# Second position terms in a bank of their own, and five smaller moves, in a fused recurrent layer on eight cores

## The diff under test

- The second position terms (p = 3 and p = 7) get the bank `ps_ff[1]` instead of `ps_pd`. On TensorE `value_sums(3)` and `value_sums(7)` now stand right after the keys, ahead of `project_summed`, and don't wait for the reading of the term before. ScalarE's `outer_scaled` for them moves: p = 3 stands ahead of `whole(5)`, p = 7 behind the weights of part 5.
- The threshold of the ternary weights uses `ps_ff[0]`, and both signs wait for it and for the reading of term 3.
- The lag products of tile 3 move from c = 1 to c = 2.
- `down((0, 1))` moves from the end of c = 4 into c = 5, behind `value_sums(7)`; the copy `copy_h(1)` moves ahead of the trigonometry of that chunk and `copy_h(3)` ahead of the position term.
- `wo` is loaded in two transfers.
- VectorE sums cosine and sine rows of the last odd steps, and TensorE projects one row where it projected two.
- The reciprocal `q` moves from GpSimd (a power) to VectorE.

`y` is computed by two additions in both kernels.

```diff
+LAGS_AT = {1: (1, 2), 2: (3,)}
+SECOND_TERMS = tuple(p for blocks in POSITION_AT for p in blocks[1:])
...
-        ps_sums = ps_pd.rearrange("p (a j l) -> p a j l", a=2, j=2)
+        ps_sums = [(ps_ff[1] if c in SECOND_TERMS else ps_pd).rearrange("p (a j l) -> p a j l", a=2, j=2) for c in range(CB)]
...
-            sp.dma_start(wo[:, :, :], w_o.rearrange("(a p) m -> p a m", p=P)).then_inc(s_wo, 16)
+            for n in range(2):
+                blocks = slice(n * CB // 2, (n + 1) * CB // 2)
+                sp.dma_start(wo[:, blocks, :], w_o.rearrange("(a p) m -> p a m", p=P)[:, blocks, :]).then_inc(s_wo[n], 16)
...
# GpSimd, c == 2
-                    nc.gpsimd.tensor_tensor(q, rms, neg_one, ALU.pow).then_inc(s_q, 1)
# VectorE, chunk loop
+                    if p == SECOND_TERMS[0]:
+                        threshold()
                     bind_pos(p)
...
-                    threshold()
-
+                    dve.wait_ge(s_q, 3)
+                    nc.vector.reciprocal(q, rms).then_inc(s_q, 1)
+            odd_rows = assoc[:, (CB - 1) % NP, :, ODD, :]
...
+            nc.vector.tensor_tensor(odd_rows[:, COS, :], odd_rows[:, COS, :], odd_rows[:, SIN, :], ALU.add).then_inc(s_last, 1)
# ScalarE
-                act.wait_ge((s_lagged, s_wthr)[n], 1)
+                act.wait_ge(s_wthr, 1)
+                act.wait_ge(s_w, 2 * (SECOND_TERMS[0] + 1))
...
+                if c == 4:
+                    copy_h(1)
                 if c + 2 < CB:
                     key_trig(c + 2)
+                if c == 2:
+                    outer_scaled(POSITION_AT[2][1])
                 if c < 4:
                     whole(c + 3)
...
-                for p in POSITION_AT[c][1:]:
-                    if c != 3:
-                        outer_scaled(p)
...
                 if c == 4:
-                    copy_h(1)
                     copy_h(2)
+                    copy_h(3)
...
                 if c == 4:
-                    copy_h(3)
                     part_weights(5)
+                    outer_scaled(POSITION_AT[5][1])
# TensorE
-                need(pe, s_w, 2 * c)
+                if c in SECOND_TERMS:
+                    need(pe, s_hT, R if c == SECOND_TERMS[1] else 0)
+                else:
+                    need(pe, s_w, 2 * c)
...
+                if c in (2, 5):
+                    value_sums(POSITION_AT[c][1])
                 if c == 5:
-                    value_sums(POSITION_AT[5][1])
+                    down((0, 1))
                 if 0 < c < CB - 1:
                     project_summed(c - 1)
                 if c == 2:
-                    value_sums(POSITION_AT[2][1])
...
-                if c == 1:
-                    project_lags()
+                if c in (1, 2):
+                    project_lags(LAGS_AT[c])
...
                 if c == 4:
                     h_back(3)
-                    down((0, 1))
...
-            project_assoc(CB - 1, ODD, assoc[:, (CB - 1) % NP, :, ODD, :], 2).then_inc(s_out, 1)
+            project_assoc(CB - 1, ODD, assoc[:, (CB - 1) % NP, :, ODD, :], 1).then_inc(s_out, 1)
```

More of the change, by code:

```diff
@@ L5 @@
 import concourse.bass as bass
-from concourse import mybir
+from concourse import bass, mybir
 ALU = mybir.AluOpType
@@ L125, in build @@
         mean, var = mean_var[:, :, 0], mean_var[:, :, 1]
-        small = sb("small", [P, 10, R])
-        half, neg_half, neg_one, rms_eps, var_eps, rstd, sd, rms, q, spare = (small[:, i, :] for i in range(10))
+        small = sb("small", [P, 9, R])
+        half, neg_half, rms_eps, var_eps, rstd, sd, rms, q, spare = (small[:, i, :] for i in range(9))
         warm = sb("warm", [P, 1])
@@ L170, in build @@
         ps_out = ps_total.rearrange("p (r m) -> p r m", m=DM)
-        s_x, s_par, s_wo, s_wvt, s_wu, s_wd = (sem(n) for n in ("x_in", "params_in", "w_o_in", "w_v_t_in", "w_up_in", "w_down_in"))
-        s_wk, s_wv = ([sem(f"{name}_in_{n}") for n in range(count)] for name, count in (("w_k", 3), ("w_v", 2)))
+        s_x, s_par, s_wvt, s_wu, s_wd = (sem(n) for n in ("x_in", "params_in", "w_v_t_in", "w_up_in", "w_down_in"))
+        s_wk, s_wv, s_wo = ([sem(f"{name}_in_{n}") for n in range(count)] for name, count in (("w_k", 3), ("w_v", 2), ("w_o", 2)))
         s_const, s_ones, s_ident, s_trow, s_warm = (sem(n) for n in ("constants_set", "ones_set", "ident_done", "t_row_done", "warmers_ready"))
@@ L253, in lag_weights @@
                 blocks = slice(n * CB // 2, (n + 1) * CB // 2)
+                pool.wait_ge(s_wo[n], 16)
                 nc.gpsimd.tensor_tensor(w_lag[:, blocks, :, :], wo[:, blocks, :].unsqueeze(2).broadcast_to((P, CB // 2, 3, DM)),
@@ L299, in _ @@
                 nc.gpsimd.affine_select(signed[:, n, :], source[:, :], [[-1, P]], ALU.is_equal, 0.0, base=0, channel_multiplier=1).then_inc(s_ident, 1)
-            nc.gpsimd.memset(neg_one, -1.0).then_inc(s_const, 1)
             nc.gpsimd.memset(rms_eps, RMS_EPS).then_inc(s_const, 1)
-            pool.wait_ge(s_const, 6)
+            pool.wait_ge(s_const, 5)
             nc.gpsimd.tensor_tensor(spare, half, neg_half, ALU.pow)
@@ L310, in _ @@
             v_low(1)
-            pool.wait_ge(s_wo, 16)
             pool.wait_ge(s_coef, 3)
@@ L324, in _ @@
                     v_low(2)
-                if c == 2:
-                    pool.wait_ge(s_q, 3)
-                    nc.gpsimd.tensor_tensor(q, rms, neg_one, ALU.pow).then_inc(s_q, 1)
         @block.vector
@@ L344, in chunk_weights @@
                 for j, row in enumerate((SIN, COS)):
-                    nc.vector.scalar_tensor_tensor(ps_w[:, j, :], ps_sums[:, 0, j, :], phase_of(c, row, 0), outer[:, c % 2, j, :], ALU.mult, ALU.add).then_inc(s_w, 1)
+                    nc.vector.scalar_tensor_tensor(ps_w[:, j, :], ps_sums[c][:, 0, j, :], phase_of(c, row, 0), outer[:, c % 2, j, :], ALU.mult, ALU.add).then_inc(s_w, 1)
             def bind_pos(c):
@@ L393, in threshold @@
                 dve.wait_ge(s_wsum, 1)
-                nc.vector.tensor_scalar(wthr[:, :], ps_ff[1][:, 0:2], 0.5 / (FF * DM), None, ALU.mult).then_inc(s_wthr, 1)
+                nc.vector.tensor_scalar(wthr[:, :], ps_ff[0][:, 0:2], 0.5 / (FF * DM), None, ALU.mult).then_inc(s_wthr, 1)
             def ternary(n):
@@ L513, in _ @@
                 if c == 2:
-                    threshold()
+                    dve.wait_ge(s_q, 3)
+                    nc.vector.reciprocal(q, rms).then_inc(s_q, 1)
+            odd_rows = assoc[:, (CB - 1) % NP, :, ODD, :]
             dve.wait_ge(s_asum, CB)
-            nc.vector.tensor_tensor(assoc[:, (CB - 1) % NP, :, ODD, :], ps_odd, trig[:, (CB - 1) % NT, :, L:T], ALU.mult).then_inc(s_last, 1)
+            nc.vector.tensor_tensor(odd_rows, ps_odd, trig[:, (CB - 1) % NT, :, L:T], ALU.mult).then_inc(s_last, 1)
+            dve.wait_ge(s_last, 2)
+            nc.vector.tensor_tensor(odd_rows[:, COS, :], odd_rows[:, COS, :], odd_rows[:, SIN, :], ALU.add).then_inc(s_last, 1)
             dve.wait_ge(s_gate, R)
@@ L584, in outer_scaled @@
                 for j, row in enumerate((SIN, COS)):
-                    nc.scalar.mul(outer[:, c % 2, j, :], ps_sums[:, 1, j, :], phase_of(c, row, 1)).then_inc(s_outer, 1)
+                    nc.scalar.mul(outer[:, c % 2, j, :], ps_sums[c][:, 1, j, :], phase_of(c, row, 1)).then_inc(s_outer, 1)
             def part_weights(c):
+                act.wait_ge(s_wo[2 * c // CB], 16)
                 if c == 0:
-                    act.wait_ge(s_wo, 16)
                     act.wait_ge(s_coef, 2)
@@ L752, in value_sums @@
                     pe.wait_ge(s_pdlo, 2)
-                need(pe, s_w, 2 * c)
-                split_product(ps_pd, wv, xpd, c, s_wvhi, 2 * c // CB + 1, s_wvlo).then_inc(s_pd, 1)
+                if c in SECOND_TERMS:
+                    need(pe, s_hT, R if c == SECOND_TERMS[1] else 0)
+                else:
+                    need(pe, s_w, 2 * c)
+                split_product(ps_sums[c].rearrange("p a j l -> p (a j l)"), wv, xpd, c, s_wvhi, 2 * c // CB + 1, s_wvlo).then_inc(s_pd, 1)
             def project_parts(c):
@@ L769, in project_assoc @@
                         last_product = nc.tensor.matmul(ps_out[:, 2 * a + e, :], rows[:, j, :].rearrange("p (l a) -> p a l", a=2)[:, a, :], wo[:, c, :],
-                                                        start=(c == 0 and e == EVEN and a == 0), stop=(c == CB - 1 and j == SIN), skip_group_check=True)
+                                                        start=(c == 0 and e == EVEN and a == 0), stop=(c == CB - 1 and j == terms - 1), skip_group_check=True)
                 return last_product
@@ L784, in lag_products, with project_lags @@
                 return last
-            def project_lags():
+            def project_lags(tiles):
                 pe.wait_ge(s_lagged, 1)
-                for later in range(1, R):
+                for later in tiles:
                     for side in range(2):
@@ L861, in _ @@
                 if c == 2:
-                    value_sums(POSITION_AT[2][1])
```

(6 more changed lines are left out.)

## The program it belongs to

```python
xn = layernorm(x)                                  # x: (8, 512, 128)
# attention: 16 heads of 64, C = 1024 channels
k = exp(1j * 10 * (xn @ Wk));  v = xn @ Wv
rotors = exp(1j * t * freqs)
pos   = real(cumsum(v * rotors) * conj(rotors)) / sqrt(t + 1)
assoc = real(cumsum(v * conj(shift(k, 1))) * k) / sqrt(t + 1)
s = (pos * gate[:, 0] + assoc * gate[:, 1]) @ Wo
# feed-forward with ternary weights (sign where |w| > mean|w| / 2), rows divided by their rms
g = silu(ternary(gelu(ternary(xn, w_up)), w_down))
out = x + s * g
```

## Where the time went without the edit

| | value |
|---|---|
| median of 3 runs | 76.61 us |
| the profiled execution: its time, its span | 76.74 us, 75.0 us |
| spans of cores 0 to 7 | 73.5, 74.6, 74.1, 75.0, 73.6, 73.5, 73.7, 73.1 us |
| mean granted TensorE clock of core 3, of core 1 | 0.961, 1.000 |
| busy in core 3: TensorE, VectorE, ScalarE, GpSimd | 61.7, 60.5, 58.8, 59.5 us |
| share of the chain that ended last: ScalarE, TensorE, VectorE | 38%, 30%, 11% |

### Its profile

How to read it: one execution, slowest core, us unless ns; L and a number is a source line. 1 busy time by engine, 2 the same in 40 slices (tenths; PEclk the granted TensorE clock), 3 DMA queues, 4 the chain that set the end, 5 groups by cost and what they waited for, 6 DMA issues and landing times.

```text
span 75.0 us, 1159 instructions; the slowest of 8 cores (73.1 to 75.0 us)
## 1 busy us (share of the span) xinstructions
PE 61.7 (82%) x309; PEld 46.8 (62%) x309; DVE 60.5 (81%) x141; ACT 58.8 (78%) x148; POOL 59.5 (79%) x68
## 2 busy tenths in 40 slices
PE   3997698599999959998399999994899978699600
PEld 1343485366657928795179878892889937499500
DVE  3099988999999999595999999999819499997260
ACT  3405689499999999958996498999999999899000
POOL 6819797999999999999896899999895958792000
PEclk9999999999999999999975899999999999999985
DMA  0538999840000000000000000000000000000003
GB/s 0 149 82 176 236 267 225 268 145 0 4 0 0 13 0 0 0 0 0 0 0 0 0 0 4 0 0 0 9 0 0 0 4 0 0 0 0 0 28 112
DMA packets 4310, 3.23 MB, mean 43 GB/s; under 512 B 336, under 2 KB 3664, under 8 KB 4304
## 3 DMA queue, kind: packets, MB, share of 16 engines
q1 hardware_dynamic: 4160, 3.15, 16.1%
q10 hardware_dynamic: 144, 0.02, 0.2%
HBM read 2.90 MB, written 0.26 MB: 42 GB/s over the span
## 4 chain that ended last, share of the span: by engine, by line
ACT 38%; PE 30%; DVE 11%; DMA 10%; issue 6%; SPq 1%; DVEq 0%; ACTq 0%
PE psum L769 9%; PE psum L728 8%; ACT w_part L592 8%; DMA wv_in<-w_v_dram 6%; ACT outer L585 4%; ACT trig L579 4%; PE psum L791 4%; DMA xt<-x_dram 4%; PE psum L761 3%; ACT trig L576 3%; DVE psum L375 3%; PE psum L821 3%; ACT turn_n L557 3%; PE psum L800 2%; ACT hT L619 2%
## 5 line engine op out<-in xcount | busy, mean ns | idle before, releaser
L273 POOL TENSOR_TENSOR assoc<-assoc,trig 128x1024 f32<-128x1024 f32 x7 | 16.6, 2378 | 1.8 <-DVE assoc L387 1.8
L261 POOL TENSOR_TENSOR turned<-pos_s,rot 128x512 f32<-128x512 f32 x8 | 10.2, 1279 | 1.9 <-DVE pos_s L361 1.7
L382 DVE TENSOR_TENSOR_SCAN assoc<-psum,assoc 128x255 f32<-128x255 f32 x16 | 10.1, 671 | 0.0
L592 ACT ACTIVATE w_part<-wo,coef 128x128 f32<-128x128 f32 x32 | 10.1, 415 | 0.0
L769 PEld LDWEIGHTS psum<-wo,assoc 128*128 128x128 f32 x64 | 9.4, 213 | 0.6
L769 PE MATMUL psum<-wo,assoc 128*128 128x128 f32 x64 | 9.4, 298 | 0.0
L279 POOL TENSOR_TENSOR assoc<-assoc 128x512 f32<-128x512 f32 x7 | 8.9, 1276 | 0.5
L761 PE MATMUL psum<-w_part,y 128*128 128x256 f32 x32 | 8.2, 385 | 0.3 <-POOL y L268 0.3
L367 DVE SCALAR_TENSOR_TENSOR assoc<-psum,par,trig 128x510 f32<-128x510 f32 x8 | 6.0, 745 | 2.7 <-PE psum L728 2.3
L345 DVE SCALAR_TENSOR_TENSOR psum<-psum,rot,outer 128x128 f32<-128x128 f32 x16 | 4.9, 351 | 2.3 <-ACT outer L585 2.1
L375 DVE SCALAR_TENSOR_TENSOR psum<-psum,par,trig 128x512 f32<-128x512 f32 x8 | 6.1, 757 | 0.8 <-ACT trig L570 0.2
(11 more groups left out here) (139 smaller groups left out, 171.2 us busy)
## 6 DMA issues: line engine op xcount, KB each, us to landing
wv_in<-w_v_dram SPq DMA_DIRECT2D x2, 256.0 KB, 5.5
wo<-w_o_dram SPq DMA_DIRECT2D x1, 512.0 KB, 6.7
wvt<-w_v_t_dram SPq DMA_DIRECT2D x1, 512.0 KB, 8.5
xt<-x_dram SPq DMA_DIRECT2D x1, 256.0 KB, 2.9
wk_in<-w_k_dram SPq DMA_DIRECT2D x1, 256.0 KB, 8.7
wu_in<-w_up_t_dram SPq DMA_DIRECT2D x1, 256.0 KB, 6.7
wd_in<-w_down_t_dram SPq DMA_DIRECT2D x1, 256.0 KB, 7.0
out_dram<-res SPq DMA_DIRECT2D x2, 128.0 KB, 2.2
```

The source lines that it names most:

```text
L261: nc.gpsimd.tensor_tensor(turned[:, :, :, :], pos_s[:, c % 2, :, :].unsqueeze(2).broadcast_to((P, 2, 2, NL)), chunk_rotors(c).unsqueeze(1) ...
L273: nc.gpsimd.tensor_tensor(rows, rows, trig[:, c % NT, :, :], ALU.mult).then_inc(s_aprobe, 1)
L382: nc.vector.tensor_tensor_scan(row, ps_assoc[:, j, 0:L - 1], row, 0.0, ALU.add, ALU.add).then_inc(s_ascan, 1)
L592: nc.scalar.mul(w_part[:, c, n, :], wo[:, c, :], coef[:, c, n:n + 1]).then_inc(s_wpart, 1)
```

## Forecast, written ahead of the run

The prediction took ScalarE as the limit behind chunk 2: waits of some 1.7 us plus 0.5 us at the end give 2.2 us, so 76.6 becomes 74.4, taken as 74.2 us for core 3's clock dip; range 72.8 to 75.5 us.

## On the chip

The edit saved 4.4% of the run time.

The changed kernel takes 73.47 us (median of 4 runs, 73.08 to 73.78) against 76.61 us (median of 3, 76.44 to 77.39); the ratio is 0.956, with a 95% interval of 0.946 to 0.966, and by the means of these runs 3.4 us were gained, from 76.8 to 73.4. In later measurements on the same chip the kernel before had medians of 76.90 us (7 runs) and 76.67 us (8 runs).

The account below looks back on a forecast made before the run.

Parts of the forecast that it names:

- From there the limit is ScalarE: Behind the second position term at chunk 2, ScalarE's nearly gapless work sets the end; closing its waits gains some 1.7 us.
- ScalarE's few waits: Core 1, from 27 us to the copy of the parts: idle 1.02, 0.23, 0.25 and 0.23 us, some 1.7 us gained.
- VectorE's larger gain: VectorE may gain 3 to 4 us near chunk 5, but ScalarE's unchanged work keeps this from the end.
- The rival at chunk 5: Copies ahead of position term 6 on ScalarE delay VectorE; only about 0.8 us left, 75.8 us; within 2% had chance 0.19.
- The lag products: Around chunk 2 on TensorE: moving those of tile 3 takes 1.0 us out of the second position term's way.
- The last products: At the end TensorE does 4 of 16 records fewer, saving 0.5 us; VectorE's extra addition is hidden.
- The sum of 2.2 us: Whole kernel: ScalarE's waits, some 1.7 us, and TensorE's last products, 0.5 us, together gain 2.2 us.
- from the ordinary core to the slowest: Core 3, with a lower clock, gains at least as much; 74.2 instead of 74.4 us for its clock dip.
- GpSimd's power and the split of wo gain nothing that reaches the end: Moving the reciprocal q off GpSimd and loading wo in two transfers add nothing to the gain at the end.

## Afterwards

### Why the prediction was right, and where it fell short

**The main cause.** Before the change ScalarE waited 1.02 us near chunk 2 for TensorE's product of the second position term, and nothing behind it could make this up. The change makes the product earlier. With this part alone put back into the changed kernel (shared bank, late product, all lag products in one stretch) ScalarE waited 1.03 us again, every core took 1.3 to 1.6 us more from the copy of the lags to the end, and the kernel took 75.31 us instead of 73.47. That is 1.8 of the 3.4 us gained (76.8 to 73.4 us by the means), the largest part.

**"From there the limit is ScalarE": right in the main.** The forecast added up ScalarE's few waits, 1.7 us to the copy of the parts, and said that VectorE's larger gain, 3 to 4 us near chunk 5, would not reach the end. Core 1 gained 1.68 us up to that copy. The match is in part luck: one of the four waits, 0.25 us, stayed, and 0.2 us came from somewhere that was not traced. With the part at chunk 5 put back alone, VectorE idled 1.36 us more, not 3 to 4, the stretch to the end grew by 0.47 us and the time went to 74.04 us. In the changed kernel VectorE waits 0.61 us for ScalarE at the reciprocal that the last scans need; the first 0.61 us of VectorE's idle time near chunk 5 only replace that wait, and what goes beyond does reach the end in part.

**The rival at chunk 5 fell.** The copies that now stand ahead of a position term on ScalarE were to hold VectorE up, and to leave a time of 75.8 us. In core 6 of the changed kernel VectorE comes to that term at 52.04 us after 0.20 us of idle time behind its own instruction, the same as before the change, and doesn't wait for ScalarE.

The Trainium skill, "Perfetto Trace Analysis", section "Identifying the Most-Contended Engine", says to take the engine with the highest occupancy and optimize it first; its section "Optimization Strategy" adds that kernels have regimes, and that one should look for the gaps of the engine within one of them. Of the three engines that the page judges by occupancy, the first rule picks VectorE, at 81% of the span before, ahead of GpSimd at 79% and ScalarE at 78%. The second picks ScalarE: between the copy of the lags and the copy of the parts it idled 1.73 us in core 1, and VectorE 3.2 us. The runs here go with the second, and against the first.

**The lag products: right.** The forecast put them 1.0 us in the way of the second term. With all of them back in one stretch and nothing else changed, ScalarE waited 0.61 us for the term and the kernel took 74.46 us.

**The last products: right.** Four records fewer were to save 0.5 us, and VectorE's extra addition to cost nothing. The 16 records of 2.05 us became 12 of 1.58 us with no wait ahead of them. This was read from the traces and not tried alone.

**The sum of 2.2 us: right for the ordinary core.** From the copy of the lags to the end of the span the median core went from 46.03 to 43.64 us, 2.39 us less.

**The step that fell short: from the ordinary core to the slowest.** The time of the kernel is that of its slowest core, and the forecast allowed 0.2 us for what such a core gains beyond the others. In the two profiles the slowest core gained 3.1 us (75.0 to 71.9), 0.7 more than the median core's 2.39, and by the ratio the time fell by 3.4 us. Before the change two things made single cores late, and both are absent from the profile after:

- In one core TensorE's clock fell to the lower of its two levels after an idle time of 1.35 us, the 512-column products went from 0.39 to 0.63 us, ScalarE's wait for the product behind them from 0.23 to 1.78 us, and the core lost 1.5 us. In another kernel with the old order (the kernel before with `wo` in two transfers) this happened in three of eight cores, each with 47.4 to 47.5 us instead of 46.0. The changed kernel has no such idle time there, and no core of its profile fell. The mean clock of each core, on record for every execution, tells more: it was 0.961 to 0.977 in the four cores whose fall the profiles show, and 0.983 or more in all others of the profiles. By this mark 39 of 192 cores fell in the later executions of the kernel before and of the kernel before with the split, and none of 120 in the changed kernel and its three variants without the idle time. In the two variants of the changed kernel with 1.30 to 1.35 us of idle time at this place it was 2 of 64. So no fall was seen without the idle time, but the idle time alone doesn't give the rate of the old order; what else has a part in it stays open.
- In another core `wo` came 2.97 us late for GpSimd, ScalarE waited 0.32 us for TensorE's keys near 32 us and 0.70 us for GpSimd's power near 42 us, and the core took 1.0 us more than the median.

**"GpSimd's power and the split of wo gain nothing that reaches the end": wrong.** With `wo` in one transfer and all else changed, the kernel took 74.32 us instead of 73.47; three cores lost 1.0 to 1.3 us. With the power back on GpSimd it took 73.71 us, and all cores took 0.2 us more. The forecast left out that GpSimd has next to no gaps behind the load of `wo` in a core where that load is late, so that a late start stays late. The Trainium skill, "PSUM — Partial Sum Buffer", section "Engine vs sequencer instructions", says that the queues of ScalarE, VectorE and GpSimd are strictly first in, first out; this trace agrees in that GpSimd, held for 2.14 us at 13 us, began a product at 41.08 us that it began at 39.77 us in the same core with two transfers. TensorE waited 0.97 us at 41 us for the sum `y` that GpSimd makes just ahead of that product, and ScalarE 1.20 us for TensorE at 43 us. Yet the split alone, put into the kernel before, gave a ratio of 1.004 (0.999 to 1.009): in all nine of its executions the slowest core had a fallen clock, and the cores that the split helps were not the slowest.

**The sum of the parts.** Put back one at a time, the parts cost, from the copy of the lags to the end, 1.39 (chunk 2), 0.47 (chunk 5) and 0.2 us (`q`); the last products give 0.5 by the traces. Together 2.6 us against 2.39 measured; parts that are put back one at a time need not add up exactly. The late cores stand beside this sum, not in it.

### What to carry to other kernels

Find the engine that has no gaps behind the place of the change, and price a change by the gaps that it closes there: here 1.36 us of idle time on another engine were worth 0.47 us, and ScalarE's 1.02 us and what followed 1.39. On several cores do the sum twice, once for the ordinary core and once for the slowest, and look through all cores for what makes a single one late; measure each from a fixed point behind the first loads, where 0.2 us can be seen that the times hide. A part that gives nothing alone (the split of a load) can be worth 0.85 us once the cause that hid it is gone, so a failed try of a part is no proof against it.

### What the runs showed of the hardware

- The same idle time of 1.35 us at the same place was followed by a lower TensorE clock in some cores and not in others of one execution: in 1 of 8 cores of the kernel before and in 3 of 8 of the kernel before with the split. It came within 1.2 us of the end of the idle time, and cost each of them 1.5 us. Judged by the mean clock, 39 of 192 cores in the executions of these two kernels fell, 2 of 64 in two variants of the changed kernel with 1.30 to 1.35 us of idle time there, and none of 120 without it.
- The wait for one 512 KB load of `wo` differed between the cores of one execution by up to 2.97 us (0 to 2.97 us before, 0.35 to 2.25 us in the changed kernel with one transfer). In two transfers of 256 KB the largest wait in any core was 0.21 us.
